# The last chunk's sums at 320 columns in four convolutions, and one store on another queue

**Trace summary.** The page is one execution under the profiler, slowest core; times in us unless marked ns, Lnnn a source line. Parts: engine busy times, 40 slices in busy tenths (PEclk is TensorE's granted clock), DMA queues, the critical chain, the costliest instruction groups (busy, mean ns, idle before and its releaser), DMA issues. The chain is left out here.

```text
span 2293.2 us, 39801 instructions
## 1 busy us (share of the span) xinstructions
PE 1988.8 (87%) x12771; PEld 921.8 (40%) x12772; DVE 1824.2 (80%) x2668; ACT 1396.5 (61%) x2005; POOL 539.7 (24%) x488
## 2 busy tenths in 40 slices
PE   5888888998498898999989898989898887799998
PEld 3556554666244444444432222222222222354545
DVE  7999994997388888888879999999999998442222
ACT  4998884666265665666659787878787786100000
POOL 3544542111011111111120176029302020310000
PEclk9999999999699999999999999999999999899999
DMA  0000002566500000000024444444444442100000
GB/s 22 0 0 0 0 0 84 183 230 234 130 11 8 11 8 8 11 11 8 11 57 124 113 123 108 122 115 119 115 118 115 117 111 71 38 1 1 1 10 20
DMA packets 278335, 147.14 MB, mean 64 GB/s; under 512 B 175231, under 2 KB 273941, under 8 KB 278190
## 3 DMA queue, kind: packets, MB, share of 16 engines
q1 hardware_dynamic: 275908, 144.06, 22.5%
q10 hardware_dynamic: 2282, 1.20, 0.2%
HBM read 103.40 MB, written 41.78 MB: 63 GB/s over the span
## 5 line engine op out<-in xcount | busy, mean ns | idle before, releaser
L1727 DVE SCALAR_TENSOR_TENSOR counts<-counts,att_a 128x1792 f32<-128x1792 f32 x263 | 530.0, 2063 | 23.8 <-ACT counts L1698 23.8
L1698 ACT ACTIVATE counts<-ps 128x896 f32<-128x896 f32 x526 | 454.4, 915 | 106.0 <-PE ps L1625 104.7
L1625 PE MATMUL ps<-att_q,att_k 99*128 99x448 bf16 x1400 | 335.9, 363 | 28.5 <-issue 24.2
L1634 PE MATMUL ps<-counts,att_v 128*32 128x448 f32 x2104 | 258.0, 563 | 39.7 <-DVE counts L1727 10.9
L499 ACT ACTIVATE counts<-ps 128x899 f32 x261 | 246.8, 946 | 43.4 <-PE ps L446 32.7
L1625 PEld LDWEIGHTS ps<-att_q,att_k 99*128 99x128 bf16 x1400 | 109.9, 99 | 356.1 <-issue 167.0
L619 PE MATMUL ps<-counts 128*128 128x512 bf16 (+1 forms) x1050 | 206.8, 358 | 18.4 <-DVE counts L687 18.4
L442 PE MATMUL ps<-hot 128*128 128x192 bf16 (+1 forms) x523 | 161.8, 327 | 56.4 <-ACT hot L502 47.3
L1444 POOL TENSOR_TENSOR max_far_a<-max_far_a,max_far_b 128x768 bf16<-128x768 bf16 (+1 forms) x50 | 83.6, 1671 | 527.3 <-DVE counts L1474 527.3
L1431 ACT ACTIVATE max_rise<-ps 128x768 f32<-128x768 f32 (+1 forms) x150 | 123.3, 822 | 132.4 <-PE ps L1391 131.6
L1469 DVE CUSTOM_DVE_ANT_1 counts<-ps,counts 128x768 f32<-128x768 f32 (+1 forms) x150 | 146.2, 975 | 72.4 <-ACT counts L1431 47.2
(11 more groups left out here) (240 smaller groups left out, 3419.8 us busy)
## 6 DMA issues: line engine op xcount, KB each, us to landing
att_k<-keys SPq DMA_DIRECT2D x175, 198.0 KB
att_v<-values SPq DMA_DIRECT2D x175, 128.0 KB
counts_turned<-counts SPq DMA_DIRECT2D x25, 784.0 KB, 4.9
att_a<-counts_turned SPq DMA_DIRECT2D x175, 112.0 KB
max_q<-queries SPq DMA_DIRECT2D x25, 192.0 KB, 3.0
att_q<-queries SPq DMA_DIRECT2D x24, 173.2 KB
queries<-fl_cuts SPq DMA_DIRECT2D x24, 128.0 KB
keys<-fl_cuts SPq DMA_DIRECT2D x24, 128.0 KB
```

Of the source, the lines that this page charges most:

```text
L1625: last = nc.tensor.matmul(m.bank[2 * (n % NS) + z][:, 0:CW], k[i][:, 2 * h + z, :], q[:, 2 * h + z, :], start=True, stop=True)
L1634: last = nc.tensor.matmul(m.bank[2 * NS + d % 2][VW * z:VW * (z + 1), 0:CW], vv[d // 2 % DG][:, head, :], quad[(2 * SB * c + d) % NQ][:, z ...
L1698: nc.scalar.activation(e[n % NE][:, :, :], m.ps[:, 2 * (n % NS):2 * (n % NS) + 2, 0:CW], ACT.Exp).then_inc(exped, 1)
L1727: v.scalar_tensor_tensor(w, w, FINITE, a[i % DG][:, :].unsqueeze(1).to_broadcast([P, 4, CW]), op0=ALU.min, op1=ALU.mult).then_inc(weighed, 1)
```

**Old kernel.**

- median of 3 runs: 2293.35 us (2290.33 to 2294.26)
- profiled execution: 2294.91 us, span 2293.2 us
- TensorE matmul busy: 1988.8 us (87%)
- VectorE busy: 1824.2 us (80%)
- ScalarE busy: 1396.5 us (61%)
- the chain that ended last, by line: TensorE, line 619: 13% of the span
- HBM over the span: 63 GB/s

**Computes.**

```python
# layer 0: relation layer
msg = (node + relation) @ W_neighbor
agg = jax.ops.segment_sum(msg, edge_dst, num_segments=h.shape[0])
node_repr = jax.nn.relu(agg * norm + h @ loop_weight)
# layer 1: attention over the edges, with keys K and queries Q
K = jax.nn.relu(x @ key_kernel + key_bias)[col]
...
# layer 2
agg = jax.ops.segment_sum(feat_src[src], dst, num_segments=n)
rst = agg @ weight
# layer 3: two of these, with a relu between
h = x @ W
agg = jax.ops.segment_sum(h[src] * norm[:, None], dst, num_segments=num_nodes)
```

**Change tried.** The sums of the last chunk take 320 columns where they took 384, in the first layer (the relation sums ahead of it stay at 384) and in the three convolutions at the end, with the additions and copies that read them. The last chunk's key gaps, six stores, were issued by ScalarE's queue behind its six stores of keys; now SyncE's queue issues them, behind its last store of the turned counts.

```diff
+USED = tuple(min(k * P, -(-(N - at * P) // 64) * 64) for k, at in zip(CHUNKS, FIRST))
...
             for i in range(3 * NCH):
                 k, c = i // NCH, i % NCH
-                n = CHUNKS[c] * P
+                n = USED[c]
                 at = FIRST[c] * P
...
             for i in range(3 * NCH):
-                n = CHUNKS[i % NCH] * P
+                n = USED[i % NCH]
                 act.wait_ge(summed, i + 1)
...
                 for i in range(lo + 2, hi):
                     store_turned(i)
-                if p + 1 < NCH:
-                    store_gaps(sp, p)
+                store_gaps(sp, p)
...
                     if c < NCH:
-                        n, at = CHUNKS[c] * P, FIRST[c] * P
+                        n, at = USED[c], FIRST[c] * P
...
             store_cuts(act, NCH - 1, 1, ks, K_PIECES, k_cut, k_stored)
-            store_gaps(act, NCH - 1)
...
-                        v.tensor_tensor(aggt[:, 0:n], aggr[:, 0:n], bank_agg[p % 2][:, 0:n], op=ALU.add)\
+                        v.tensor_tensor(aggt[:, 0:USED[p]], aggr[:, 0:USED[p]], bank_agg[p % 2][:, 0:USED[p]], op=ALU.add)\
                          .then_inc(agg_added, 1)
```

**Estimate beforehand.** The prediction took the final convolutions to be bound by TensorE alone and the first layer by TensorE and VectorE, both full. Savings 6.0 + 0.1 + 0.7 + 2.5 = 9.3 us took 2293.35 to 2284.0 us, range 2279.5 to 2288.5 us.

**After the run.** New time over old: 0.9968, so close to no change.

| | before | after |
|---|---|---|
| median of 7 runs each | 2292.85 us (2290.33 to 2295.51) | 2285.99 us (2283.03 to 2287.58) |
| ratio, 95% interval | | 0.9968 (0.9956 to 0.9979) |
| profiled execution, its span | 2294.91 us, 2293.2 us | 2286.60 us, 2284.9 us |

A forecast was written before the change was run, and what follows sets the result against it.

The forecast's parts named there:

- The convolutions: Three convolutions at the end, bound by TensorE: 64 fewer columns save 26.7 ns on each of 225 matmuls, 6.0 us.
- The copy behind the last sums: End of the convolution stage: the 0.50 us copy shrinks by a sixth, 0.1 us.
- The first layer's columns: First layer, both engines full: of 2.0 us of TensorE a third counts, as VectorE hands on the inputs, 0.7 us.
- The store on the other queue: First layer's end: differences issued on SyncE's queue beside the keys save 2.5 us of their 4.47 us issue.
- The way to a slower kernel: Stores at the first layer's end: two queues hold each other up, 22 us later, 2308.6 us; chance of slower 0.04.

**Why the prediction was right, and where it was too large.**

The main cause of the gain is settled: the three convolutions at the end are bound by TensorE, whose matmuls there take time by their columns, and 225 of them became 26.7 ns shorter, 6.0 us. With the convolutions' columns changed alone the kernel took 2285.17 us against 2290.87 us, ratio 0.9970 (0.9958 to 0.9982); the whole change has 0.9968 (0.9956 to 0.9979). With everything but these columns changed it took 2290.03 us, ratio 0.9989 (0.9980 to 0.9999): 0.8 us by the medians, 0.2 to 4.6 us by the interval, so a small gain of the rest stays possible. With 256 columns instead of 320 the gain doubled, ratio 0.9946, and a matmul took 162.7, 136.0 and 109.4 ns at 384, 320 and 256 columns.

**The convolutions, forecast 6.0 us: right.** The forecast took 53.3 ns for 128 columns from two chunk sizes of the trace before and halved it. The trace after shows 26.7 ns less per matmul and 2.01 us less per layer. VectorE's work between the layers stayed hidden, even at 256 columns: the chain of waits has only TensorE's work from the first matmul of the stage to the last.

**The copy behind the last sums, forecast 0.1 us: right in kind**, 0.50 to 0.45 us.

**The first layer's columns, forecast 0.7 us: not found.** The step was to count a third of TensorE's 2.0 us because both engines were full. But the addition that takes the sums waited for VectorE's earlier work, and TensorE being done sooner did not bring it forward: it ended 173.8 us after the first sum before and 173.9 us after, and the wait between the last matmul and the addition grew from 2.94 to 3.83 us. With these columns changed alone the ratio was 1.0005 (0.9995 to 1.0016), a gain of 1.1 us at most by the interval. A share of a saving is no estimate where the next step waits for the other engine; by the traces the term should have been nil.

**The store on the other queue, forecast 2.5 us: this is the largest term that the runs don't show.** The step was that the differences, issued beside the keys, would save about half of the 4.5 us that their issue took behind them. They were issued earlier, but took twice as long, 9.24 us where they had taken 4.47 alone, while the keys took 9.26 us where they had taken 9.02. On average of four executions with the store behind the keys and three with it beside them, the last issue came 1.6 us sooner after the first key store, and the next stage's load came 3.5 us after that issue instead of 2.0, which took nearly all of it back. From the first key store to that load there were 14.7 us behind the keys and 14.6 us beside them. With the store moved alone the ratio was 0.9996 (0.9986 to 1.0005), 0.4 us by the medians. This allows a gain of up to 3.2 us, so 2.5 us aren't excluded by the times; they are only not shown. What held the stores was settled only in part. While the differences were issued alone the transfer engines were only 0.27 busy, and the six issues took 4.47 to 4.49 us in each of four executions, so there the issue itself seems to have set the pace, as the forecast assumed. Beside the keys they met engines that were 0.89 busy, in part with the large store of turned counts: without that store the issue took 6.6 and 5.6 us instead of 9.3 and 9.2, in one execution. But in the last 3.7 us of issue the engines were only 0.43 busy, and why the issue was still slow there, and the landing late, stays open. The Trainium skill, page "DMA: Bandwidth & Descriptors", section "Issuing engines are not separate DMA queues", says that transfers started by different engines run on the same 16 and that a second issuer saves only the time to start them. The end of the stores fits this, 14.6 us against 14.7; which engines a transfer ran on no run here shows.

**The way to a slower kernel**, that the two queues would hold each other up and cost 22 us, is half seen: the differences took twice as long to issue beside the keys, the keys hardly longer, and nothing here came near the 22 us.

About 6.1 of the forecast 9.3 us are shown by the runs, and the measured 6.9 us lie 0.8 us above them, less than executions of the same code differ by (2290.33 to 2295.51 us before the change). So the forecast was right by its largest term; of the other 3.2 us the runs show little: by the medians 0.8 us for the store and the first layer's columns together, 0.4 us for the store alone and a loss of 2.4 us for the columns alone, and the whole change is no faster than the convolutions' columns alone (2285.99 and 2285.17 us). The range held the time because it let the stores and the first layer be worth nothing.

**What to carry to other kernels.**

Where one engine runs a stage without gaps, two sizes of the same instruction in one trace give the price of a column, and the saving is that price times the count: it came true to a tenth of a microsecond a layer. Where two engines are both nearly full, find which one the next step actually waits for; the saving on the other may then be worth nothing, as here, and not a part. A store moved to an idle queue saves issue time only if it is issued there as fast as before, and it still has to land. If the issue of each store it goes beside already takes longer than elsewhere in the trace (a median of 1.5 us for the last keys before the change, 0.6 us for the keys of the chunk ahead of them), something other than the queue may be holding them up, and the moved stores may meet it too.

**What the runs showed of the hardware that was not expected.**

- The granted clock after a pause isn't the same from one execution to the next. The convolutions' stage starts at half the clock (1.2 GHz) after some 18 us of idle TensorE. Busy time by window where the clock was coming up, before (the stage began at 1961.31 us) and after (at 1958.09 us); the third figure from the end is the granted clock:

```profile
1964.00:1965.00 1.00, 1.00 (x5) 0.34 (x3) 1.00 (x2) 0.47 (x1) 1.00 (x2) 0.61 0.00 0
```

```profile
1963.00:1964.00 1.00, 1.00 (x4) 0.39 (x3) 1.00 (x2) 0.32 (x1) 1.00 (x3) 0.64 0.00 0
```

  It rose about 3 us into the stage before and 5 us after, and the first 87 matmuls took 20.64 and 21.71 us. So 1.1 us of the 6.1 us were hidden in the profiled pair, by nothing that the change does to these matmuls. In the first layer the same six matmuls took 0.91 us in three of the four kernels with 320 columns, and 1.62 us in the fourth and in all four with 384.
- Parts with identical instructions differ by more than the effects in question: from the first layer's end to the convolutions the eight profiles range from 1371.9 to 1377.0 us.
- Stores issued on two queues at once took about equally long, although they differ in size (96 and 30 KB each): 9.3 and 9.2 us for six in the changed kernel, 9.4 and 9.4 us with the convolutions at 384 columns, 8.0 and 7.5 us with the store moved alone, 6.6 and 5.6 us without the last large store.
